# A Mamba-2 and spline-MLP layer on one core: the decays laid out as 32 heads by four chunks on 128 partitions

### What does this kernel compute?

```python
proj = hidden_states @ in_proj_w.T
gate, hBC, dt = jnp.split(proj, [INTER, INTER + CONV_DIM], axis=-1)
...
A = -jnp.exp(A_log)
dt = jnp.clip(jax.nn.softplus(dt + dt_bias), DT_MIN, DT_MAX)
xdt = padseq(xs * dt[..., None])
Ad = padseq(A[None, None, :] * dt)
A_cum = jnp.cumsum(Ad, axis=-1)              # within a chunk
L = jnp.exp(_segment_sum(Ad))
M = G * L                                    # G = C B^T
Y_diag = M @ xdt
decay_states = jnp.exp(A_cum[:, :, :, -1:] - A_cum)
state_decay = jnp.exp(A_cum)
```

### Which lines change?

The 128 partitions now hold 32 heads times four chunks: partition 32 q + h is head h in chunk q, with 128 columns. The dt projection writes its four row groups with narrow fp32 matmuls of 32 rows (six instructions of 512 columns in split precision before). Softplus, the scan, the exponentials and the split work on 128x128 tiles; the three bf16 parts stand side by side in the columns of a3, and no longer in rows. The transposes for dt and the decays (DD, ET) take all four chunks at once. The stores of the parts and of the exponentials to DRAM are made in four pieces each, in the same DRAM layout; the loads are as before.

```diff
-        dz = sb("dz", [R3, ST])
+        dz = sb("dz", [P, P])            # de, dl, dw, acum likewise
-        a3 = sb("a3", [R3, ST], BF16)
-        tt_f = sb("tt_f", [2 * HEADS, ST])
+        a3 = sb("a3", [P, REP, P], BF16)
+        dt_half = sb("dt_half", [P, P])
+        to_end = sb("to_end", [P, P])
...
-                sp.dma_start(a_dram[s].rearrange("(p t) -> p t", p=R3), a3[:]).then_inc(sm["st_parts"], 16)
+                for q in range(NQ):
+                    rows = bass.AP(a_dram[s].tensor, q * P, [[ST, HEADS], [HEADS * ST, REP], [1, P]])
+                    sp.dma_start(rows, a3[HEADS * q:HEADS * (q + 1), :, :]).then_inc(sm["st_parts"], 16)
                 sp.wait_ge(sm["exp_acum"], s + 1)
-                sp.dma_start(e_dram[s].rearrange("(p t) -> p t", p=HEADS),
-                             dl[0:HEADS, :]).then_inc(sm["st_exp"], 16)
+                for q in range(NQ):
+                    rows = bass.AP(e_dram[s].tensor, cols(q).start, [[ST, HEADS], [1, P]])
+                    sp.dma_start(rows, dl[HEADS * q:HEADS * (q + 1), :]).then_inc(sm["st_exp"], 16)
...
+            def project_dt(s, B):
+                pj_free(s, B, "DT", 0)
+                bank = pj[pj_bank(B, "DT", 0)]
+                n = 0
+                for k in range(KT):
+                    for a in (xnt_h, xnt_l):
+                        for q in range(NQ):
+                            last = nc.tensor.matmul(bank[HEADS * q:HEADS * (q + 1), 0:P], wdt[:, k, :],
+                                                    a[:, k, cols(q)].bitcast(F32), start=(n == 0),
+                                                    stop=(n == 2 * KT - 1), skip_group_check=True)
+                        n += 1
+                last.then_inc(sm["pj_done"], 1)
...
-                    project(s, B, "DT", 0, win_h, win_l, INTER + CB * P, R3)
+                    project_dt(s, B)
...
-                    for q in range(NQ):
-                        last = nc.tensor.matmul(pseg[0][:, q * 2 * HEADS:(q + 1) * 2 * HEADS], tt_f[:, cols(q)],
-                                                ident[0:2 * HEADS, 0:2 * HEADS], start=True, stop=True)
-                    last.then_inc(sm["tt_psum"], 1)
+                    nc.tensor.transpose(pseg[0][:, 0:P], dt_half[:], ident[:])
+                    nc.tensor.transpose(pseg[0][:, P:2 * P], to_end[:], ident[:]).then_inc(sm["tt_psum"], 1)
...
-                    for q in range(NQ):
-                        end = cols(q).stop
-                        last = nc.tensor.matmul(pseg[1][:, q * HEADS:(q + 1) * HEADS],
-                                                dl[0:HEADS, end - 1:end].broadcast_to([HEADS, P]),
-                                                ident[0:HEADS, 0:HEADS], start=True, stop=True)
-                    last.then_inc(sm["et_psum"], 1)
+                    nc.tensor.matmul(pseg[1][:, 0:P], dl[:, P - 1:P].broadcast_to([P, P]), ident[:], start=True,
+                                     stop=True).then_inc(sm["et_psum"], 1)
...
-                    if A and 0 <= t < NQ:
-                        c = slice(t * P, (t + 1) * P)
-                        nc.scalar.activation(tt_f[HEADS:2 * HEADS, c], acum[HEADS:2 * HEADS, c], ACT.Exp, scale=-1.0,
-                                             bias=acum[HEADS:2 * HEADS, c.stop - 1:c.stop]).then_inc(
-                                                 sm["decay_ready"], 1)
-                    if A and t == NQ:
+                        nc.scalar.activation(to_end[:], acum[:], ACT.Exp, scale=-1.0,
+                                             bias=acum[:, P - 1:P]).then_inc(sm["decay_ready"], 1)
                         nc.scalar.activation(dl[:], acum[:], ACT.Exp).then_inc(sm["exp_acum"], 1)
...
-                        for t in range(NQ):
-                            c = slice(t * P, (t + 1) * P)
-                            last = V.tensor_tensor_scan(acum[:, c], ones[0:R3, :], de[:, c], 0.0, ALU.mult, ALU.add)
-                        last.then_inc(sm["scan_done"], 1)
+                        V.tensor_tensor_scan(acum[:], ones[:], de[:], 0.0, ALU.mult,
+                                             ALU.add).then_inc(sm["scan_done"], 1)
...
                 for c in range(REP):
                     src = dw if c else acum
-                    out = a3[0:n, :].rearrange(tiles, b=BATCH, h=HB)
-                    val = src[0:n, :].rearrange("p (b h l) -> p b h l", b=BATCH, h=HB)
-                    one = bass.AP(ones, 0, [[P, n], [0, BATCH], [0, HB], [0, P]])
-                    ins = Gp.tensor_tensor(out, val, one, ALU.mult)
+                    ins = Gp.tensor_tensor(a3[:, c, :], src[:], ones[:], ALU.mult)
                     if c < REP - 1:
                         link(ins)
-                        n -= HEADS
-                        left = dw[0:n, :].rearrange("p (b h l) -> p b h l", b=BATCH, h=HB)
-                        link(Gp.tensor_tensor(left, src[0:n, :].rearrange("p (b h l) -> p b h l", b=BATCH, h=HB),
-                                              a3[0:n, :].rearrange(tiles, b=BATCH, h=HB), ALU.subtract))
+                        link(Gp.tensor_tensor(dw[:], src[:], a3[:, c, :], ALU.subtract))
```

More of the change, by code:

```diff
@@ L195, in spline_unit @@
     return slice(0, P // 2), 512 * n, min(512 * n + 512, WROW)
-N_CONST = 4 + 2 * REP
+N_CONST = 4 + 2 * NQ
 N_SEG = 8 * REP
@@ L238, in mamba_ffn_kernel @@
         wgu_h, wgu_l = sb("wgu_h", [P, KT, 2 * FFN], F32R), sb("wgu_l", [P, KT, 2 * FFN], F32R)
+        wdt = sb("wdt", [P, KT, HEADS])
         wdn = sb("wdn", [P, FB, HID])
@@ L250, in mamba_ffn_kernel @@
         cb = sb("cb", [P, CB])
-        dtb = sb("dtb", [R3, 1])
-        alog = sb("alog", [R3, 1])
-        a_neg = sb("a_neg", [R3, 1])
+        dtb = sb("dtb", [P, 1])
+        alog = sb("alog", [P, 1])
+        a_neg = sb("a_neg", [P, 1])
         dsk = sb("dsk", [P, XB])
@@ L267, in mamba_ffn_kernel @@
         gz = sb("gz", [P, ZB, ST])
-        dz = sb("dz", [R3, ST])
[L269 to L272, removed]
-        a3 = sb("a3", [R3, ST], BF16)
-        tt_f = sb("tt_f", [2 * HEADS, ST])
+        dz = sb("dz", [P, P])
+        de = sb("de", [P, P])
+        dl = sb("dl", [P, P])
+        dw = sb("dw", [P, P])
+        acum = sb("acum", [P, P])
+        a3 = sb("a3", [P, REP, P], BF16)
+        dt_half = sb("dt_half", [P, P])
+        to_end = sb("to_end", [P, P])
         res = sb("res", [P, NQ, HID])
@@ L302, in mamba_ffn_kernel @@
         y = sb("y", [P, XB, ST])
-        tt = sb("tt", [P, NQ, 2 * HEADS])
+        tt = sb("tt", [P, 2, NQ, HEADS])
         gm = sb("gm", [P, NQ, P])
@@ L355, in mamba_ffn_kernel @@
         place_psum basis_ready poly_ready poly_t poly_t_ready spline_psum spline_act spline_dve
-        set_dve set_act pad_zero in_high in_low out_w w_trans w_high w_low
+        set_dve set_act pad_zero in_high in_dt in_low out_w w_trans w_high w_low
         spline_gate spline_up spline_down
@@ L402, in _ @@
                 n += 1
-            for c in range(REP):
+            for c in range(NQ):
                 rr = slice(c * HEADS, (c + 1) * HEADS)
@@ L442, in spread @@
                 sp.wait_ge(sm["parts_ready"], s + 1)
-                sp.dma_start(a_dram[s].rearrange("(p t) -> p t", p=R3), a3[:]).then_inc(sm["st_parts"], 16)
+                for q in range(NQ):
+                    rows = bass.AP(a_dram[s].tensor, q * P, [[ST, HEADS], [HEADS * ST, REP], [1, P]])
+                    sp.dma_start(rows, a3[HEADS * q:HEADS * (q + 1), :, :]).then_inc(sm["st_parts"], 16)
                 sp.wait_ge(sm["exp_acum"], s + 1)
-                sp.dma_start(e_dram[s].rearrange("(p t) -> p t", p=HEADS),
-                             dl[0:HEADS, :]).then_inc(sm["st_exp"], 16)
-                sp.wait_ge(sm["st_parts"], 16 * (s + 1))
-                sp.wait_ge(sm["st_exp"], 16 * (s + 1))
+                for q in range(NQ):
+                    rows = bass.AP(e_dram[s].tensor, cols(q).start, [[ST, HEADS], [1, P]])
+                    sp.dma_start(rows, dl[HEADS * q:HEADS * (q + 1), :]).then_inc(sm["st_exp"], 16)
+                sp.wait_ge(sm["st_parts"], 16 * NQ * (s + 1))
+                sp.wait_ge(sm["st_exp"], 16 * NQ * (s + 1))
                 if s:
@@ L627, in step @@
                     if not B:
+                        pe.wait_ge(sm["in_dt"], 1)
                         pe.wait_ge(sm["in_low"], 1)
-                    project(s, B, "DT", 0, win_h, win_l, INTER + CB * P, R3)
+                    project_dt(s, B)
                 elif kind == "X":
@@ L693, in step @@
                     pe.wait_ge(sm["dt_ready"], s + 1)
-                    pe.wait_ge(sm["decay_ready"], NQ * s + NQ)
-                    for q in range(NQ):
-                        last = nc.tensor.matmul(pseg[0][:, q * 2 * HEADS:(q + 1) * 2 * HEADS], tt_f[:, cols(q)],
-                                                ident[0:2 * HEADS, 0:2 * HEADS], start=True, stop=True)
-                    last.then_inc(sm["tt_psum"], 1)
```

(47 more changed lines are left out.)

### What does the profiler show before the change?

The page is one execution under the profiler, slowest core; times in us unless marked ns, Lnnn a source line. Parts: engine busy times, 40 slices in busy tenths (PEclk is TensorE's granted clock), DMA queues, the critical chain, the costliest instruction groups (busy, mean ns, idle before and its releaser), DMA issues.

```text
span 942.2 us, 14331 instructions
## 1 busy us (share of the span) xinstructions
PE 823.2 (87%) x5257; PEld 563.4 (60%) x5257; DVE 673.5 (71%) x999; ACT 562.4 (60%) x1052; POOL 390.7 (41%) x329
## 2 busy tenths in 40 slices
PE   1989848999889997999889998999889997999775
PEld 1468624568556774568556775668556774568334
DVE  6268518886698748886689748886698748876555
ACT  1474237763867557763867447763867557763672
POOL 4052808522555038422565027522555038422342
PEclk9999959999999999999999999999999999999788
DMA  4343010030200320030200320030200310030100
GB/s 143 146 146 52 1 30 1 8 49 6 68 1 8 54 67 2 9 48 6 68 1 9 54 67 1 8 48 6 68 1 8 54 46 1 8 50 6 45 1 23
DMA packets 29590, 33.41 MB, mean 35 GB/s; under 512 B 7376, under 2 KB 24272, under 8 KB 29136
## 3 DMA queue, kind: packets, MB, share of 16 engines
q1 hardware_dynamic: 29520, 32.50, 14.6%
HBM read 23.81 MB, written 8.68 MB: 34 GB/s over the span
## 4 chain that ended last, share of the span: by engine, by line
PE 59%; DVE 25%; ACT 5%; issue 5%; POOL 4%; SPq 2%; DMA 1%; DVEq 0%; POOLq 0%; ACTq 0%
PE ps L552 24%; PE ps L560 14%; DVE acc L1076 8%; DVE lm L382 6%; PE ps L598 5%; PE ps L579 4%; PE ps L734 3%; PE ps L512 2%; PE ps L742 2%; ACT lm L897 2%; DVE inter L1099 1%; ACT lm L899 1%; PE ps L606 1%; DVE xnt_l L1087 1%; DVE res L1178 1%
## 5 line engine op out<-in xcount | busy, mean ns | idle before, releaser
L897 ACT ACTIVATE lm<-ps 128x512 f32<-128x512 f32 x256 | 152.0, 594 | 151.7 <-PE ps L579 150.9
L382 DVE TENSOR_TENSOR lm<-lm,gm 128x512 f32<-128x512 f32 x200 | 168.1, 843 | 71.0 <-ACT lm L899 70.9
L899 ACT ACTIVATE lm<-lm 128x512 f32<-128x512 f32 x256 | 161.6, 631 | 8.0
L1076 DVE SCALAR_TENSOR_TENSOR acc<-pre,cw,acc 128x512 f32<-128x512 f32 x144 | 158.1, 1098 | 8.1 <-ACT halo L852 8.0
L598 PE MATMUL ps<-lm,xpad 128*32 128x128 f32 x2048 | 109.9, 290 | 37.9 <-DVE y L1064 19.2
L382 POOL TENSOR_TENSOR lm<-lm,gm 128x512 f32<-128x512 f32 x56 | 75.8, 1354 | 137.9 <-ACT lm L899 137.9
L560 PE MATMUL ps<-wdn,inter 128*128 128x256 f32 x512 | 122.9, 383 | 0.0
L579 PE MATMUL ps<-segr,segl 128*128 128x512 bf16 x256 | 99.6, 395 | 23.5 <-DMA segr<-a_parts 16.0
L598 PEld LDWEIGHTS ps<-lm,xpad 128*32 128x32 f32 x2048 | 41.7, 109 | 126.8 <-issue 80.7
L811 ACT ACTIVATE th<-ps 128x512 f32<-128x512 f32 x96 | 57.1, 595 | 96.3 <-PE ps L552 94.6
L552 PE MATMUL ps<-xnt_h,wgu_h 128*128 128x512 f32 x256 | 111.5, 435 | 1.9 <-DVE wgu_l L1047 1.5
(11 more groups left out here) (170 smaller groups left out, 1451.2 us busy)
## 6 DMA issues: line engine op xcount, KB each, us to landing
e_sb<-e_rows SPq DMA_DIRECT2D x64, 128.0 KB, 5.2
xin<-in_hidden_states SPq DMA_DIRECT2D x16, 256.0 KB, 4.0
res<-in_hidden_states SPq DMA_DIRECT2D x16, 256.0 KB, 3.1
out<-res SPq DMA_DIRECT2D x16, 256.0 KB, 2.3
spline_w<-wv SPq DMA_DIRECT2D x3, 1032.0 KB, 4.9
segl<-a_parts SPq DMA_DIRECT2D x96, 8.0 KB
segr<-a_parts SPq DMA_DIRECT2D x96, 8.0 KB
raw_in<-in_in_proj_w SPq DMA_DIRECT2D x1, 1376.0 KB, 6.5
```

The lines of the kernel that those rows point to most:

```text
L382: return eng.tensor_tensor(slot, slot, gm[:, k // G, :].unsqueeze(1).broadcast_to([P, 4, P]), ALU.mult)
L897: nc.scalar.activation(slot, pseg[k % 2][:], ACT.Relu).then_inc(sm["seg_read"], 1)
L899: nc.scalar.activation(slot, slot, ACT.Exp, scale=-1.0).then_inc(sm["l_ready"], 1)
L1076: ins = V.scalar_tensor_tensor(a, pre[:, j % 2, :, k:k + ST_B], cw[:, j, k:k + 1], a, ALU.mult, ALU.add)
```

### How fast was the old version?

| | |
|---|---|
| median of 3 runs | 941.44 us (940.93 to 946.51) |
| the profiled execution's own time | 943.97 us |
| its span | 942.2 us, granted clock 0.971 |
| TensorE busy | 823.2 us (87%), 5257 instructions |
| VectorE busy | 673.5 us (71%), 999 |
| ScalarE busy | 562.4 us (60%), 1052 |
| GpSimd busy | 390.7 us (41%), 329 |
| chain that ended last | PE 59%, DVE 25%, ACT 5%, issue 5%, POOL 4%, SPq 2%, DMA 1% |

### Did it help?

Change in run time: -4.8%.

The changed kernel takes 896.12 us (895.28 to 896.80, four runs) against 941.18 us (940.09 to 946.51) before on the same chip: a ratio of 0.9517, 95% interval 0.949 to 0.9544.

A forecast was written before the change was run, and what follows sets the result against it. Waits mostly over VectorE were taken to bound each first half, TensorE the tail. First-half gains of 3.3 us and 1.4 in the tail make 4.7 for seven steps, 33 at most, less 3 for new waits: 911 us, range 893 to 928.

The forecast's parts named there:

- the step that the forecast put first: First half of a step: shorter GpSimd dt pieces slow VectorE less over SBUF; 4 of about 6 us come back.
- New waits: Whole kernel: 3 us taken off the summed gain for waits that the change might add.
- The scan: VectorE's scan, first half: from 1.36 us for four to about 0.4, another 1.0 us, only partly counted as time.
- The tail: Tail of a step: ET and DD in one and two instructions instead of four each; 1.4 us back in full.
- The dt projection: TensorE's sixteen narrow fp32 matmuls at 0.35 us per four make 1.4 us, about what six wide ones take: a wash.
- the way to a slower kernel that I named: Narrow dt matmuls not four at a time, VectorE's gain swallowed by TensorE's order: 965 us; chance of slower 0.02.
- Off the path, or small: ScalarE's shorter instructions: claimed to be off the path, or of small effect; no size given.
- Start and end: At the start the chain waits for GpSimd's memsets and 24 row loads, which stay; nothing counted.

### Why was the prediction right?

The time is in the range, and the step that the forecast put first is the main cause. It is 15 us below the predicted 911, and several terms of the sum were wrong.

**The main cause: GpSimd's short dt work no longer holds up VectorE at SBUF.** Predicted as the first gain, and shown. VectorE's taps fell from a mean of 1098 ns to 855, its lm products from 843 to 727, with no change to either. GpSimd's fourteen dt instructions were made 512 columns wide again in the changed kernel, and other kernels then changed when or how GpSimd is busy. The ratio is to the kernel before, a first half is the part of a body up to the tail, and VectorE's loss is what its taps and lm products take in a body beyond 0.74 and 0.69 us each, their times without company:

| kernel | ratio | first half, us | VectorE's loss, us |
|---|---|---|---|
| before | 1 | 84.5 | 10.4 to 11.9 |
| changed | 0.9517 | 80.0 | 2.2 to 4.1 |
| changed, dt work 512 columns wide | 0.9749 | 82.3 | 9.1 to 9.4 |
| that, four of the fourteen behind the work that TensorE waits for | 0.9717 | 82.2 | 8.1 to 8.4 |
| changed, GpSimd kept busy by powers on 128x4 elements | 0.9497 | 79.7 | 2.7 to 3.4 |

So the cost lies in what the work does at SBUF, not in how late it leaves GpSimd, as long as it is no later than before: with three more of the powers, GpSimd was 3 us later than before, TensorE waited 4.74 us in one piece, and the kernel took as long as the one before (0.9963). Some 16 of the 45 us are shown in this way, 2.2 in each of seven first halves; VectorE's loss comes back nearly whole, the time by half. The ratio of the wide kernel says 22, but 5.6 us of that were lost in the last stretch of the profiled execution, where no dt work runs and the clock was 0.83 against 0.92. The wide kernel also has 3.4 us at the 1.2 GHz level in every first half, which the kernel before has not; three first halves of the changed kernel have it too, and are still 2.3 us shorter.

The kernel before shows the same thing in itself. Two of its bodies differ in one VectorE instruction (start us, us, engine):

```profile
375.63 1.26 POOL L382 TENSOR_TENSOR lm<-lm,gm 128x512 f32<-128x512 f32 x1 [0.45 <-ACT lm L899]
375.65 1.79 DVE L382 TENSOR_TENSOR lm<-lm,gm 128x512 f32<-128x512 f32 x1
```

```profile
481.71 1.83 POOL L382 TENSOR_TENSOR lm<-lm,gm 128x512 f32<-128x512 f32 x1 [0.45 <-ACT lm L899]
481.73 0.68 DVE L382 TENSOR_TENSOR lm<-lm,gm 128x512 f32<-128x512 f32 x1
```

In the first GpSimd gets SBUF and VectorE takes 1.11 us longer; in the second it is the other way round. The first halves of these bodies are 84.53 and 83.41 us: the 1.12 us between them are this one loss. The Trainium skill, in "SBUF — State Buffer", section "SBUF: two separate sides", calls the pair of ports that the two share an exclusive lock, taken by a VectorE instruction with two SBUF inputs, for the whole of it. The traces agree for these products and for the taps, and a sum with one input in PSUM took 0.68 us while a GpSimd instruction of 1.94 us ran. They don't agree for a power of 128x4: four of them filled 4.38 us, and VectorE's lm product beside them took 0.69.

**Its size.** I had VectorE losing 6 us per body to the dt work, 4 of which come back, and with 1.0 from the scan 3.3 us of time. VectorE's taps and lm products gave back 58.4 us in eight bodies, 7.3 each, and the seven first halves are 4.45 us shorter each. So the relief was put too low. It came although GpSimd's pieces shrank less than to the quarter that I had assumed: the fourteen of a body took 20.3 us before and take 7.6 now.

**New waits.** I took off 3 us for them in all. They exist: TensorE waits for VectorE's inter product 1.83 us in each body where it waited 1.56, and in three of seven bodies 3.4 us at the 1.2 GHz level follow. With ScalarE's old, longer instructions put back on the changed kernel, that wait is 1.56 us again, the clock stays up, a slow tap is gone, and the kernel is 7 us faster (0.9443). These waits are already in the 4.45 us above, so nothing was to be taken off beside it.

**The scan.** Predicted as 1.0 us per body, part of it time. The instruction did shrink (1.36 to 0.42 us), but three more scans on top of the wide work left the time where it was (0.9725 against 0.9749), and made six of seven first halves only 0.2 us longer. A wrong step: it was put too high, and by luck this offsets a part of what the relief of VectorE was put too low.

**The tail.** Predicted 1.4 us per body from the exponentials' and decays' transposes taking all four chunks at once. The tail is 1.52 shorter each time. With these made in four instructions again the changed kernel took 10 us more (0.9623), and its tail was 1.0 us longer, so mechanism and size hold for two thirds; 0.5 us of a tail has another cause, not looked for.

**The dt projection.** I called it a wash: sixteen narrow products at 0.35 us per four, as long as six wide ones. They do run four at a time, so the way to a slower kernel that I named did not come about. But they need 1.08 us, where the six wide ones took 1.64 on the chain of the kernel before (start us, us, what):

```profile
452.08 1.30 DVE xnt_l L1087 x2
...
453.42 1.64 PE ps L552 x6
```

From the body's first xnt_l to the next product on the chain it is 2.43 us where it was 2.98. That is 0.55 us in each body, a gain that I missed. It is read from the chains; no run undid it alone.

**ScalarE.** "Off the path, or small" holds only in part. On the changed kernel its old, longer instructions made the time 7 us shorter, as said above. Together with two wide products ahead of the dt projection, and beside the wide GpSimd work, they cost some 11 us (0.9792 to 0.9906). The two were not parted.

**Start and end.** I counted nothing; the first full body begins 2.6 us sooner, and the last stretch is 4.9 us shorter, of which 1.5 is its tail. In that stretch the granted clock was 0.86 before and 0.92 after, so the rest is mostly clock and not the change's work. This part is chance: with the same work the stretch took from 82.3 to 89.5 us in other kernels, at clocks of 0.93 to 0.83.

The terms add up, by the two profiled executions (47.9 us apart, where I had 30): the first halves gave 31.2 us where I had 23.1, the seven tails 10.6 where I had 9.8, the 3 us for new waits were not to be taken off beside these, the start gave 2.6 and the rest of the last stretch 3.4. What made the first halves shorter is shown for about half of their 31.2 us. With wide work, scans, tail, ScalarE and the projection's time all back, the kernel stands at 0.9906; 0.9% of the time, some 9 us, has no shown cause.

### What carries over to other kernels?

When one engine's instruction takes twice its usual time, look at what the other engine on the same SBUF ports runs at that moment; shortening or moving that work can be worth more than the work itself. To tell a port conflict from a late queue, put in instructions that keep the engine busy and touch hardly any SBUF, and match their length to the stretch they stand for: a stand-in 3 us too long pointed to the wrong theory here. Compare the stretches that the change can reach as well as whole times: 5.6 us of clock in a stretch without any dt work made one part look a third dearer than it was, and hid another's small cost. The effects of undone parts need not add up: ScalarE's old instructions made one kernel 7 us faster and, with two more products, another 11 us slower. So undo several together as well.

### What did the runs show of the hardware?

A power of 128x4 elements holds GpSimd for about 1.0 us and leaves VectorE free; a 128x512 product holds it 1.27 us and can add 1.1 us to VectorE's product. Which of the two wins is not seen in the trace's start times: with GpSimd ahead by 0.02 us both times, each won once.

TensorE's granted clock fell behind waits of TensorE, though not behind each. At one place of the body, some 12 us after its first xnt_l, waits of 2.65 us were followed by 3.4 us at 0.50 in seven of seven bodies (wide dt work), waits of 1.83 us in three of seven (changed kernel), and waits of 1.56 us in none (the kernel before, and with ScalarE's old instructions). A wait of 4.74 us came with 6.8 us at that level. It is the 1.2 GHz level, and products took 0.63 us in place of 0.40.
